# The second mixing stage: who does which pass, and in which order

## The diff under test

The groups are 2, 4, 4, 4, 4, 4 and 3 tiles in place of 4, 4, 4, 4, 4 and 5. The masks and reciprocals of all 25 tiles are made at once. From the second group on GpSimd masks a node's own values and adds them; ScalarE applies the first norm by scale and shift, GpSimd multiplies it by gamma, and VectorE adds `x` for a whole group in one instruction. VectorE divides the message sums three groups ahead. The loads have another order: the values of two groups, Wo, the residuals of two groups, then the router's weights, gamma and the router's bias, and TensorE begins the first group's messages ahead of the wait for the last three. In the other stages, names of semaphores for turned and copied tiles become two shared counters (`tile_turned`, `tile_copied`), with no other effect on their order.

```diff
@@ -2316,7 +2317,7 @@
 assert SLOTS % FR == 0
 
 
-GROUPS_OF = [(0, 4), (4, 8), (8, 12), (12, 16), (16, 20), (20, WIN)]
+GROUPS_OF = [(0, 2), (2, 6), (6, 10), (10, 14), (14, 18), (18, 22), (22, WIN)]
...
 
-        NG, RING = len(GROUPS_OF), 4
+        NG, RING, AHEAD = len(GROUPS_OF), 4, 3
         wo = sb("wo", [P, DC, D])
...
         @block.vector
         def _(v):
             c = k.chain_on(v)
 
-            def message(r):
+            def scale(r):
                 lo, hi = GROUPS_OF[r]
-                n, at, b = hi - lo, slice(lo, hi), r % 2
-                four = [P, n, H1, F1]
-                acc = k.acc1[:, at, H1:H1 + D].rearrange("p w (h f) -> p w h f", h=H1)
-                vals = val[b][:, 0:n, :].rearrange("p w (h f) -> p w h f", h=H1)
-                c.link(v.tensor_scalar(nz[:, 0:n, :], k.acc1[:, at, 0:H1], 0.0, None, ALU.is_equal))
-                c.link(v.tensor_tensor(inv[:, 0:n, :], nz[:, 0:n, :], k.acc1[:, at, 0:H1], ALU.add))
-                c.link(v.reciprocal(inv[:, 0:n, :], inv[:, 0:n, :]))
-                c.inc(v.tensor_tensor(acc, acc, inv[:, 0:n, :].unsqueeze(3).to_broadcast(four), ALU.mult))
-                v.wait_ge(val_in[b], 16 * (r // 2 + 1))
-                c.link(v.tensor_tensor(vals, vals, nz[:, 0:n, :].unsqueeze(3).to_broadcast(four), ALU.mult))
-                v.tensor_tensor(k.acc1[:, at, H1:H1 + D], val[b][:, 0:n, :], k.acc1[:, at, H1:H1 + D], ALU.add
+                acc = by_head(k.acc1[:, lo:hi, H1:H1 + D])
+                c.inc(v.tensor_tensor(acc, acc, inv[:, lo:hi, :].unsqueeze(3).to_broadcast([P, hi - lo, H1, F1]),
+                                      ALU.mult))
+                marks["scaled", r] = c.count
+
+            def first_message():
+                lo, hi = GROUPS_OF[0]
+                vals = by_head(val[0][:, 0:hi, :])
+                v.wait_ge(val_in[0], 16)
+                c.link(v.tensor_tensor(vals, vals, nz[:, 0:hi, :].unsqueeze(3).to_broadcast([P, hi, H1, F1]), ALU.mult))
+                v.tensor_tensor(k.acc1[:, 0:hi, H1:H1 + D], val[0][:, 0:hi, :], k.acc1[:, 0:hi, H1:H1 + D], ALU.add
                                 ).then_inc(msg, 1)
 
...
-            def inverse(which, r):
+                ins.then_inc(k.ln_var, 1)
+
+            def scale_and_shift(which, r):
                 lo, hi = GROUPS_OF[r]
-                v.wait_ge(std_ready, ln + 2 * r + which + 1 if not which or r == NG - 1 else ln + 2 * r + 3)
+                v.wait_ge(k.ln_std, var_no[which, r])
                 c.link(v.reciprocal(rstd[:, which, lo:hi], std[:, which, lo:hi]))
+                v.scalar_tensor_tensor(out=shift[:, which, lo:hi], in0=mv[:, which, lo:hi, 0], scalar=-1.0,
+                                       in1=rstd[:, which, lo:hi], op0=ALU.mult, op1=ALU.mult).then_inc(shift_ready, 1)
 
             def add_residual(r):
+                base = GROUPS_OF[r][0]
                 v.wait_ge(xin_in[r % 2], 16 * (r // 2 + 1))
                 for pair in pairs_of(r):
                     lo, hi = 2 * pair, min(2 * pair + 2, WIN)
                     v.wait_ge(mm_done, hi)
-                    base = GROUPS_OF[r][0]
                     at = z[r % 2][:, lo - base:hi - base, :]
                     v.tensor_tensor(at, ps_y[pair % 3][:, 0:(hi - lo) * D].rearrange("p (w d) -> p w d", d=D), at,
                                     ALU.add).then_inc(z_done, 1)
                 v.wait_ge(z_done, pairs_of(r)[-1] + 1)
-
-            def apply_first(r):
+                statistics(0, r, lambda w: z[r % 2][:, w - base, :])
+
+            def add_features(r):
+                lo, hi = GROUPS_OF[r]
+                v.wait_ge(weighted, hi)
+                v.tensor_tensor(k.comb[:, lo:hi, 0:D], z[r % 2][:, 0:hi - lo, :], k.x[:, lo:hi, :], ALU.add
+                                ).then_inc(mixed, 1)
+                v.wait_ge(mixed, r + 1)
+                statistics(1, r, lambda w: k.comb[:, w, 0:D])
+
+            c.link(v.tensor_scalar(nz[:, :, :], k.acc1[:, :, 0:H1], 0.0, None, ALU.is_equal))
+            marks["nz"] = c.count
+            c.link(v.tensor_tensor(inv[:, :, :], nz[:, :, :], k.acc1[:, :, 0:H1], ALU.add))
+            c.link(v.reciprocal(inv[:, :, :], inv[:, :, :]))
+            scale(0)
+            first_message()
+            for r in range(1, AHEAD):
+                scale(r)
+            add_residual(0)
+            for r in range(NG):
+                scale_and_shift(0, r)
+                if r:
+                    scale_and_shift(1, r - 1)
+                if r + AHEAD < NG:
+                    scale(r + AHEAD)
+                if r + 1 < NG:
+                    add_residual(r + 1)
+                add_features(r)
+            scale_and_shift(1, NG - 1)
...
+        @block.gpsimd
+        def _(pool):
+            pool.iota(k.comb[:, :, 2 * D:COMB], pattern=[[P, WIN], [0, COMB - 2 * D]], base=0, channel_multiplier=1,
+                      allow_small_or_imprecise_dtypes=True).then_inc(w2_padded, 1)
+
+            def message(r):
+                lo, hi = GROUPS_OF[r]
+                n, vals = hi - lo, val[r % 2]
+                pool.wait_ge(val_in[r % 2], 16 * (r // 2 + 1))
+                pool.tensor_tensor(by_head(vals[:, 0:n, :]), by_head(vals[:, 0:n, :]),
+                                   nz[:, lo:hi, :].unsqueeze(3).to_broadcast([P, n, H1, F1]), ALU.mult
+                                   ).then_inc(masked, 1)
+                pool.wait_ge(masked, r)
+                pool.wait_ge(k.dve_steps, marks["scaled", r])
+                pool.tensor_tensor(k.acc1[:, lo:hi, H1:H1 + D], vals[:, 0:n, :], k.acc1[:, lo:hi, H1:H1 + D], ALU.add
+                                   ).then_inc(msg, 1)
+
+            def weigh(r):
                 lo, hi = GROUPS_OF[r]
                 for w in range(lo, hi):
-                    c.inc(v.scalar_tensor_tensor(out=z[r % 2][:, w - lo, :], in0=z[r % 2][:, w - lo, :], scalar=mv[:, 0, w, 0:1],
-                                                 in1=gamma[:, :], op0=ALU.subtract, op1=ALU.mult))
-                c.wait()
-                for w in range(lo, hi):
-                    c.inc(v.scalar_tensor_tensor(out=k.comb[:, w, 0:D], in0=z[r % 2][:, w - lo, :], scalar=rstd[:, 0, w:w + 1],
-                                                 in1=k.x[:, w, :], op0=ALU.mult, op1=ALU.add))
-                c.wait()
-
-            def second_shift(r):
+                    at = z[r % 2][:, w - lo, :]
+                    pool.wait_ge(first_normed, w + 1)
+                    pool.tensor_tensor(at, at, gamma[:, :], ALU.mult).then_inc(weighted, 1)
+
+            pool.wait_ge(k.dve_steps, marks["nz"])
+            for r in range(1, AHEAD):
+                message(r)
+            pool.wait_ge(loaded, all_loaded)
+            for r in range(NG):
+                weigh(r)
+                if r + AHEAD < NG:
+                    message(r + AHEAD)
+            pool.wait_ge(weighted, WIN)
+            pool.memset(k.w2_1[HID1:P, :, :], 0.0).then_inc(w2_padded, 1)
+
...
-            message(0)
-            v.wait_ge(loaded, all_loaded)
-            v.wait_ge(rwt_t, 1)
-            v.tensor_copy(rwt[:, :, :], ps_l[:, 0:DC * E1].rearrange("p (c e) -> p c e", c=DC)
-                          ).then_inc(rwt_ready, 1)
-            message(1)
-            add_residual(0)
-            statistics(0, 0, lambda w: z[0][:, w, :])
-            for r in range(NG):
-                if r + 2 < NG:
-                    message(r + 2)
-                inverse(0, r)
-                apply_first(r)
-                statistics(1, r, lambda w: k.comb[:, w, 0:D])
-                if r + 1 < NG:
-                    add_residual(r + 1)
-                    statistics(0, r + 1, lambda w: z[(r + 1) % 2][:, w - GROUPS_OF[r + 1][0], :])
-                inverse(1, r)
-                second_shift(r)
...
+            load_val(0)
+            load_val(1)
+            sp.dma_start(wo[:, :, :], a["L1_gnn_Wo"].rearrange("(c p) f -> p c f", p=P)).then_inc(wo_in, 16)
+            load_xin(0)
+            load_xin(1)
+            sp.dma_start(rw[:, :], a["L1_ffn_router_w"]).then_inc(loaded, 16)
+            sp.dma_start(gamma[:, :], a["L1_gnn_gamma"].partition_broadcast(P)).then_inc(loaded, 16)
+            sp.dma_start(k.rb[:, :], a["L1_ffn_router_b"].partition_broadcast(P)).then_inc(loaded, 16)
+            for r in range(NG - 2):
+                sp.wait_ge(msg, r + 1)
+                load_val(r + 2)
+                if r:
+                    sp.wait_ge(mixed, r)
+                    load_xin(r + 1)
+            sp.wait_ge(mixed, NG - 2)
+            load_xin(NG - 1)
...
                 lo, hi = GROUPS_OF[r]
-                act.wait_ge(var_ready, ln + count)
+                act.wait_ge(k.ln_var, var_no[which, r])
                 act.activation(std[:, which, lo:hi], mv[:, which, lo:hi, 1], ACT.Sqrt, bias=k.eps[:, 0:1]
-                               ).then_inc(std_ready, 1)
-
...
+                               ).then_inc(k.ln_std, 1)
+
```

(164 more changed lines are left out.)

77 lines of the change are left out of this document (18 added, 59 removed).

## What the kernel has to compute

```python
msgs = jnp.where(deg[:, None, None] > 0, agg, V)
out = msgs.reshape(N, H * D) @ Wo + bo
x = out + node_features                                  # node_features: the normalised x
x = (x - mu) / jnp.sqrt(var + 1e-05) * gamma + beta      # first norm
x = residual + x
xf = _layernorm(x)                                       # second norm
logits = xf @ router_w.T + router_b
```

## The kernel as it stood

| | before |
|---|---|
| time, median of 3 | 1905.98 us (1902.02 to 1908.95) |
| time of the profiled execution: span | 1898.8 us |
| PE busy | 1325.5 us (70%) |
| DVE busy | 1426.8 us (75%) |
| ACT busy | 924.9 us (49%) |
| POOL busy | 1023.7 us (54%) |
| second mixing, first VectorE instruction to last ScalarE one | 1615.7 to 1727.5 us |
| PE / DVE / ACT busy in 1640 to 1660 us | 14.03 / 15.31 / 6.34 us |
| POOL busy in 1640 to 1720 us | 0 |
| granted TensorE clock in 1640 to 1700 us | 0.70 to 0.74 |

### Profiler output for the unedited kernel

One profiled execution on the slowest core, in us unless ns is written; L12 is line 12 of the kernel. 1 busy time (PEld: TensorE's weight loads), 2 busy tenths in 40 slices (PEclk: granted clock), 3 DMA queues, 4 the chain that ended last, 5 costly groups with the idle time before them and its releaser, 6 DMA issues. The chain is left out here.

```text
span 1898.8 us, 29197 instructions
## 1 busy us (share of the span) xinstructions
PE 1325.5 (70%) x7062; PEld 924.5 (49%) x7062; DVE 1426.8 (75%) x3656; ACT 924.9 (49%) x3196; POOL 1023.7 (54%) x1094
## 2 busy tenths in 40 slices
PE   6446556656665669998876877878878788563286
PEld 5324334434433557776444555555555554452164
DVE  5658889888889943446868999999999997776043
ACT  2345655464555443222440777777777773231032
POOL 2477777777777100001427777777777774101555
PEclk9767778877887759999987999999999999775599
DMA  4466767676675128000368888888888884224574
GB/s 146 148 184 209 217 201 209 204 220 204 203 207 177 51 70 321 1 0 26 136 217 257 258 260 265 268 268 270 262 266 267 268 260 145 88 80 102 184 196 136
DMA packets 168821, 353.59 MB, mean 186 GB/s; under 512 B 27799, under 2 KB 64744, under 8 KB 168532
## 3 DMA queue, kind: packets, MB, share of 16 engines
q0 software_dynamic: 58192, 175.85, 30.9%
q1 hardware_dynamic: 110469, 175.88, 29.1%
HBM read 268.43 MB, written 87.33 MB: 187 GB/s over the span
## 5 line engine op out<-in xcount | busy, mean ns | idle before, releaser
L784 POOL DMA_INDIRECT e_rows<-h_rows,src_col x416 | 413.8, 995 | 161.6 <-issue 123.7
L1302 POOL DMA_INDIRECT e_rows<-kv_rows,src_col x320 | 306.0, 956 | 100.6 <-issue 63.9
L1061 PE MATMUL e_sum<-e_rows,e_of_dst 128*128 128x264 f32 x832 | 290.9, 490 | 89.8 <-DVE e_rows L883 79.5
L1521 ACT ACTIVATE e_rows<-e_rows 128x64 f32<-128x64 f32 x1152 | 281.5, 336 | 0.3
L1584 PE MATMUL e_query<-q,e_to_dst 128*128 x1248 | 204.4, 296 | 75.8 <-DVE e_rows L1355 57.7
L1061 PEld LDWEIGHTS e_sum<-e_rows,e_of_dst 128*128 128x128 f32 x832 | 173.9, 236 | 131.3 <-DVE e_rows L883 83.2
L1624 PE MATMUL e_sum<-e_rows,e_of_dst 128*128 128x260 f32 x640 | 188.4, 418 | 2.5 <-POOL e_rows L1231 1.6
L1584 PEld LDWEIGHTS e_query<-q,e_to_dst 128*128 128x128 bf16 x1248 | 120.5, 100 | 131.7 <-issue 92.7
L986 ACT ACTIVATE e_rows<-e_rows 128x32 f32<-128x32 f32 x832 | 181.0, 305 | 0.1
L1443 DVE TENSOR_TENSOR acc<-acc,e_sum 128x260 f32 x346 | 145.4, 420 | 42.0 <-DVE acc L1443 21.0
L1302 POOL DMA_INDIRECT x<-kv_rows,src_col x96 | 92.0, 958 | 71.7 <-POOLq L2107 39.6
(11 more groups left out here) (423 smaller groups left out, 2694.0 us busy)
## 6 DMA issues: line engine op xcount, KB each, us to landing
step_of<-e_of_dst SPq DMA_DIRECT2D x104, 256.0 KB
e_of_dst<-step_of SPq DMA_DIRECT2D x104, 256.0 KB, 3.6
sorted_rows<-zeros SPq DMA_DIRECT2D x1, 14560.0 KB
rows<-sorted_rows SPq DMA_DIRECT2D x56, 260.0 KB, 2.7
e_rel<-step_rel SPq DMA_DIRECT2D x26, 512.0 KB, 4.4
step_to<-e_to_dst SPq DMA_DIRECT2D x26, 512.0 KB
e_to_dst<-step_to SPq DMA_DIRECT2D x52, 256.0 KB, 4.4
e_rows<-h_rows,src_col POOLq DMA_INDIRECT x416, 3.4
```

What stands on the lines that cost most here:

```text
L784: pool.indirect_dma_start(out=g[t // BATCH % R][:, t % BATCH, :], out_offset=None, in_=k.h_rows[:, :], in_offset=bass.IndirectOffsetOnAxis ...
L1061: pe.matmul(psm[t % NB], of_dst[q][:, s % GROUP, :], g[m % R][:, s, :], start=True, stop=True).then_inc(summed, 1)
L1302: pool.indirect_dma_start(out=rows_at(t, 1)[:, 0, :], out_offset=None, in_=k.kv_rows[:, :], in_offset=bass.IndirectOffsetOnAxis(ap=k.src_c ...
L1521: ins = act.activation(x, x, ACT.Copy, scale=row[:, plo + h:plo + h + 1])
```

## Timing with the edit

Run time stayed within half a per cent, down by 0.45%.

The changed kernel took 1897.35 us (median of 8 runs, 1894.39 to 1900.33) against 1906.91 us for the kernel before (8 runs, 1898.11 to 1909.67). The ratio is 0.9955, with a 95% interval of 0.9939 to 0.9971: 0.45% faster, about 8.6 us, clear of zero.

A forecast was written before the change was run, and what follows sets the result against it. The prediction held that the order of work, ScalarE's fixed sequence with TensorE in step, bounds the second mixing. Start (3 us won), rounds (4 us won) and end (4 us lost) gave 3 to 4 us off: likeliest 1902 us, range 1892 to 1911.

The forecast's parts named there:

- a change within 0.3%: Whole program: the time stays within 0.3% of the kernel before, chance 0.44.
- passes taken off VectorE: Second mixing: a 10.4 us pass of the norm, the nz product (7.6 us) and the equal-size sum leave VectorE.
- the order of work binds and not the busiest engine: Second mixing: ScalarE's fixed sequence, with TensorE in step, sets the time; 18.3 us a round.
- GpSimd's new work stays hidden: Second mixing: GpSimd, idle there before, takes the nz product (7.6 us) and equal-size sum without lengthening the stage.
- Start: Start of second mixing: TensorE no longer waits 11.6 us before its first message; two tiles go ahead, some 3 us won.
- End: Last rounds, without messages: the added norm (2 us each) and one more group cost 4 us.
- The first norm on ScalarE: Between turned norms and next messages: 25 more normalisations, 2.08 us per group of four, about 13 us in all.
- Rounds in between: Full rounds of the second mixing: about 1 us won in each, 4 us over the four that matter.
- The way to a slower time: Message phases: longer TensorE idle holds its clock down, each grows 2 to 3 us, ending at 1915 us; slower: 0.21.
- wait ahead of the messages: Each full round on ScalarE: of the 3.16 us before the next messages, about 2.7 us goes.
- messages with the wait behind them, for statistics or for TensorE: Each full round: ScalarE's 2.3 us wait for statistics goes; TensorE's last two message multiplications, hidden before, add 1.5 us.
- deviations and the wait for their shift: Each full round on ScalarE: the deviations cost 0.5 us more.

## Looking back

### Why the prediction was right in direction and short in size

The prediction was 1902 us, 3 to 4 us saved, as a sum of three terms for the start, the rounds and the end of the stage; measured were 1897.35 us, 8.6 us saved by the ratio of 0.9955, and 7.3 us in the stage of the trace. Of its three cases it had given the most weight, 0.44, to a change within 0.3%; a gain above that, which came, had 0.35.

The main cause of the outcome is the order of the loads. Before, the load of a group's values stood in SyncE's queue behind a wait for the end of an earlier round, and came late in three rounds: VectorE waited 12.7 us for the values in all, 11.3 of them in these rounds, and behind VectorE ScalarE and TensorE. One such load in the trace of the kernel before (start us, us, instruction; SPq is SyncE's queue):

```profile
1638.55 1.22 DVE L2433 TENSOR_TENSOR acc<-val,acc 128x1024 f32<-128x1024 f32 x1
...
1666.08 0.16 DVE L2476 SCALAR_TENSOR_TENSOR shift<-mv,rstd 128x4 f32<-128x4 f32 x1
...
1666.27 0.36 SPq L2392 DMA_DIRECT2D z<-xin_rows  x1
1666.67 0.51 SPq L2386 DMA_DIRECT2D val<-kv_rows  x1
...
1671.52 1.23 DVE L2432 TENSOR_TENSOR val<-val,nz 128x1024 f32<-128x1024 f32 x1 [3.44 <-DMA val<-kv_rows]
```

The buffer of these values was free when the first line ended, at 1639.8 us. The load was issued at 1666.67, behind the residual's, which waits for `shift`, and VectorE then stood 3.44 us for it.

With this order of loads alone changed, the old kernel's stage fell from 111.8 to 100.8 us and its time to a ratio of 0.9942 (0.991 to 0.9975): more than the whole change by the stage, and about as much by the ratio, whose interval takes in that of the change. With the old order of loads put back into the changed kernel the stage rose from 104.5 to 113.3 us and the ratio to 1.0014 (0.9996 to 1.0032). The prediction named this wait as what held the message and counted it as gone, 2.7 us a round. But of the new order of the loads, which took it away, it says nothing; it tells of passes taken off VectorE, and giving two of those back cost only 1.2 us. That this term came out near is in part luck.

All other parts together cost 3.8 us on top of the new loads: 104.5 us of stage with everything, 100.8 with the loads alone. With the old loads they cost 1.5 us (113.3 against 111.8), so the parts do not simply add. Point by point:

- That the order of work binds and not the busiest engine: right. VectorE lost 23 us of busy time over the program (1426.8 to 1403.8). With the masking and adding of own values given back to it the stage grew by only 1.2 us.
- That GpSimd's new work stays hidden: right for the sum, by the same run. But GpSimd and VectorE held each other up, which no term had; see the last section.
- Start, 3 us to be won because TensorE no longer waits for the last load: right in size. The first logits, now of two tiles in place of four, come 3.6 us earlier, and 3.5 us of stage are lost when TensorE is made to wait for all first loads again.
- End, 4 us to be lost to the added norm and one more group: 3.7 us. The two parts compared hold nine tiles before and eleven after; with the first norm given back to VectorE this part was 2.4 us shorter.
- The first norm on ScalarE costs 2.1 us a round in the chain: right as a line of the round, 2.0 us. Given back to VectorE, with gamma, the stage is 7.2 us shorter and the kernel's ratio 0.9931, but the three full rounds give only 0.9 us each: VectorE keeps up from the second of them on, and in the first ScalarE waited 3.0 us for it.
- Rounds in between, about 1 us saved in each and 4 us in all: this is the step that was mis-sized. They went from 17.1 to 14.6 us, 2.5 us each, 7.4 us over three rounds. The next table takes them apart.
- The way to a slower time, in which a longer idle of TensorE lowers its clock and each message phase grows by 2 to 3 us: the idle came, the loss did not. TensorE stands 4.8 us ahead of the messages' multiplications, where it stood 2.7 us at most. From the first message copy to the end of the last the granted clock was 0.60, 0.59 and 0.78 before and 0.55 and 0.62 after, and the time 5.0, 5.1 and 7.0 us before and 5.4 and 4.8 after (the trace lacks a copy of the third).

One round on ScalarE's timeline, mean of the three between the logits copies (us):

| part of the round | prediction | before | after | measured change |
|---|---|---|---|---|
| wait ahead of the messages | -2.7 | 2.4 (2.4, 1.7, 3.2) | 0 | -2.4 |
| messages with the wait behind them, for statistics or for TensorE | -2.3 + 1.5 | 7.4 | 6.7 (7.0, 6.4, 6.7) | -0.7 |
| first norm | +2.1 | 0 | 2.0 | +2.0 |
| deviations and the wait for their shift | +0.5 | 0.9 | 0.6 | -0.3 |
| copies of turned norms to the end of the logits copy | 0 | 4.3 (4.9, 4.7, 3.3) | 3.3 (3.3, 3.3, 3.3) | -1.0 |
| second norm | 0 | 2.0 | 2.0 | 0 |

So the wait ahead of the messages, the norm, and the wait for statistics and TensorE's work taken together were sized well. Two terms were not: the deviations were to cost 0.5 us more and cost 0.3 less, since both now follow each other, and the turned norms' own phase was put at nothing and gave 1.0 us.

In the two long phases of before the granted clock was 0.55 and 0.57 on average, in the short third 0.94. In the first of them it stood at 1.00 (2.4 GHz) until 1668.5 us and at 0.50 (1.2 GHz) from 1669.0 on; TensorE had just been idle 1.77 us for the second norm and then 0.80 us for the first copies. After the change it was 1.00, 1.00 and 0.97, with TensorE busy straight through from the messages. That the pauses lower the clock was only read from the traces, and the cause stays open. With the messages placed ahead of both norms the pause was 1.20 us twice and the phase 4.0 us both times; in the old kernel with its loads alone changed, a pause of only 0.69 us was followed by a phase of 4.7 us at 0.57. In that kernel all four phases stayed at 4.3 to 4.8 us, so this part of the gain does not come from the loads.

What was not tried: the new group sizes by themselves. What they give or cost is not shown.

### What to carry to other kernels

A queue of loads is an order of its own: a load whose buffer is free but which stands behind a wait for something else is late again in every round, here by 3.9, 3.4 and 4.0 us. Look for an engine that waits on a DMA once a round, and reorder the issues before moving any work; here that alone gave about as much as the whole change, and more by the stage. Work taken off an engine that is waiting gives little back, here 1.2 us for 14 us of work. Put onto the engine that the others wait for it costs time: the first norm, 13.1 us of ScalarE's work with gamma left to GpSimd, cost 7.2 us of stage. Try the parts of a combined change one at a time, since a part that costs 7 us can hide behind one that gives 11.

### What the runs showed of the hardware

VectorE and GpSimd held each other up. The timeline of the kernel after, 1656 to 1690 us (start us, us, instruction):

```profile
1660.72 1.89 POOL L2486 TENSOR_TENSOR val<-val,nz 128x1024 f32<-128x1024 f32 x1
...
1661.08 2.61 DVE L2452 TENSOR_TENSOR comb<-z,x 128x1024 f32<-128x1024 f32 x1
1662.69 3.22 POOL L2491 TENSOR_TENSOR acc<-val,acc 128x1024 f32<-128x1024 f32 x1
...
1689.46 1.23 DVE L2452 TENSOR_TENSOR comb<-z,x 128x1024 f32<-128x1024 f32 x1 [0.18 <-POOL z L2499]
```

The same addition takes 1.23 us alone and 2.61 us when it starts beside a GpSimd instruction; it ends 1.08 us after that one does. GpSimd's next instruction, begun in that time, takes 3.22 us, against 2.34 us at 1632.24 us in the same trace, where VectorE stands idle. In the kernel with the first norm on VectorE its four gamma passes took 3.90 us beside GpSimd and 1.64 us without. That much I had not put into the sum. In the changed kernel VectorE, with 34.5 us of waiting, had room for it; with the norm on VectorE it showed, as 3.0 us that ScalarE waited in one round.

The Trainium skill says in "SBUF — State Buffer", section "Who interferes with whom", that a VectorE instruction with two SBUF inputs contends with a GpSimd instruction that reads SBUF, and that the pair of ports is held exclusively. By that rule, the trace agrees: VectorE's addition grew by 1.4 us, with 1.5 us of GpSimd's instruction left when it began, and GpSimd's next one by 0.9 us, with 1.0 us of the addition left.
